# Twelve heads of the later two layers gathered by products with 0/1 matrices, with the attention lead reordered

**Trace summary.** The page is one execution under the profiler, slowest core; times in us unless marked ns, Lnnn a source line. Parts: engine busy times, 40 slices in busy tenths (PEclk is TensorE's granted clock), DMA queues, the critical chain, the costliest instruction groups (busy, mean ns, idle before and its releaser), DMA issues.

```text
span 664.1 us, 8906 instructions; the slowest of 8 cores (656.4 to 664.1 us)
## 1 busy us (share of the span) xinstructions
PE 564.9 (85%) x3208; PEld 388.3 (58%) x3208; DVE 386.0 (58%) x1091; ACT 270.6 (41%) x431; POOL 184.3 (28%) x175
## 2 busy tenths in 40 slices
PE   4768699999999999999998974488999998577887
PEld 2445344446666776877877762343545686464567
DVE  5579576844256658666677367486733444467331
ACT  6502245434324527255072143034773642215733
POOL 3400123000014705538174140003321351203513
PEclk9969899989999999999998996598999999879989
DMA  7561931102330202506223002636120430632100
GB/s 180 169 179 46 236 94 34 49 1 72 99 91 0 73 9 72 152 4 186 74 69 103 2 19 63 193 92 129 46 75 0 130 97 20 179 98 78 33 1 20
DMA packets 28747, 54.26 MB, mean 82 GB/s; under 512 B 3578, under 2 KB 15262, under 8 KB 28702
## 3 DMA queue, kind: packets, MB, share of 16 engines
q1 hardware_dynamic: 27676, 51.97, 28.8%
q10 hardware_dynamic: 1026, 1.71, 0.9%
HBM read 45.47 MB, written 7.37 MB: 80 GB/s over the span
## 4 chain that ended last, share of the span: by engine, by line
PE 58%; DVE 18%; DMA 10%; ACT 7%; issue 3%; SPq 2%; POOL 0%; ACTq 0%; DVEq 0%
PE ps L591 6%; PE ps L571 4%; DVE mx L1505 4%; PE ps L858 4%; PE ps L478 4%; DMA kT<-parts 4%; PE ps L538 4%; PE ps L479 3%; PE ps L480 3%; PE ps L860 3%; PE ps L859 3%; PE ps L622 3%; DMA qT<-xhat 3%; PE ps L564 3%; PE ps L482 2%
## 5 line engine op out<-in xcount | busy, mean ns | idle before, releaser
L1340 ACT ACTIVATE pT<-ps 128x512 f32<-128x512 f32 x160 | 90.6, 599 | 101.0 <-PE ps L571 96.5
L1505 DVE TENSOR_REDUCE mx<-ps 128x1 f32<-128x512 f32 x160 | 103.8, 683 | 43.3 <-PE ps L538 42.1
L1167 POOL TENSOR_TENSOR w_l<-stage,w_h 128x1152 fp32r<-128x1152 f32 (+1 forms) x21 | 49.9, 2382 | 191.0 <-ACT w_h L1285 191.0
L1173 POOL TENSOR_TENSOR hid_l<-hid,hid_h 128x512 fp32r<-128x512 f32 (+1 forms) x54 | 68.7, 1273 | 100.8 <-ACT hid_h L1378 100.0
L538 PE MATMUL ps<-kT,qT 128*128 128x512 f32 x160 | 67.8, 458 | 25.9 <-DMA kT<-parts 23.0
L571 PE MATMUL ps<-qT,kT 128*128 128x512 f32 (+1 forms) x192 | 67.3, 392 | 8.2 <-DMA qT<-xhat 7.2
L858 PE MATMUL ps<-w_h,hid_h 128*128 128x288 f32 x198 | 64.1, 324 | 1.1 <-DVE w_l L1478 1.1
L1376 ACT ACTIVATE hid<-ps,b 128x512 f32<-128x512 f32 (+1 forms) x54 | 35.1, 650 | 65.0 <-PE ps L482 64.7
L859 PE MATMUL ps<-w_l,hid_h 128*128 128x288 f32 x198 | 59.5, 300 | 0.0
L860 PE MATMUL ps<-w_h,hid_l 128*128 128x288 f32 x198 | 59.4, 300 | 0.0
L591 PE MATMUL ps<-pT,vals 128*32 128x512 f32 (+1 forms) x384 | 54.4, 546 | 1.9 <-ACT pT L1340 1.5
(11 more groups left out here) (256 smaller groups left out, 1050.7 us busy)
## 6 DMA issues: line engine op xcount, KB each, us to landing
stage<-in_L_w SPq DMA_DIRECT2D x24, 576.0 KB, 4.2
mod_columns<-in_mod_columns SPq DMA_DIRECT2D x6, 864.0 KB, 8.1
kT<-parts SPq DMA_DIRECT2D x12, 288.0 KB
stage<-in_L_w_qkv SPq DMA_DIRECT2D x6, 432.0 KB, 3.1
stage<-in_L_w SPq DMA_DIRECT2D x6, 432.0 KB, 4.4
qT<-parts SPq DMA_DIRECT2D x8, 288.0 KB
stage<-in_w_skew SPq DMA_DIRECT2D x6, 384.0 KB, 3.7
mod_gate<-in_mod_gate SPq DMA_DIRECT2D x6, 324.0 KB, 10.1
```

Of the source, the lines that this page charges most:

```text
L1173: gp.tensor_tensor(hid_l[:, m, 0:n], hid[m % 3][:, 0:n], hid_h[:, m, 0:n].bitcast(F32), ALU.subtract).then_inc(*sig("hidden_low", (l, e, m)))
L1340: run(pT[:, step % 2, j * N:(j + 1) * N], bank, ACT.Exp, scale=SCALE).then_inc(*read(l, "S", beat))
L1505: v.tensor_reduce(mx[g % 2][:, t * G + j:t * G + j + 1], bank, AX_X, ALU.max).then_inc(*read(l, "M", k))
```

**Old kernel.**

- time, median of 3 runs: 669.05 us (667.54 to 670.0)
- the profiled execution: its time; span of its slowest core: 665.9 us; 664.1 us
- PE busy, DVE busy, ACT busy: 564.9, 386.0, 270.6 us
- exponential, ScalarE, 128x512 (L1340): 599 ns each
- high part of a chunk, ScalarE (L1295): 0.70 us
- low part of a chunk, VectorE (L1488): 0.76 us
- values of one token tile kept, VectorE (L1498): 0.46 us
- first tile product, idle before it <- DMA `kT<-parts`: 23.0 us in 3 times, the longest 15.2
- first score products of a group, idle before <- DMA `qT<-xhat`: 7.2 us in 4 times

**Task.**

```
for layer in (L0, L2, L3):                # 512 tokens, 288 channels, 16 heads of 18
    h = ln(x) * (1 + scale_a) + shift_a   # shift, scale, gate from silu(cond) @ w_mod
    q, k, v = split(h @ w_qkv + b_qkv)    # in L2 q and k are normalised per head
    o = softmax(q @ k.T / sqrt(18)) @ v
    x = x + gate_a * (o @ w_proj + b_proj)
    h = ln(x) * (1 + scale_m) + shift_m
    x = x + gate_m * mlp(h)               # L0: 4 experts, top 2; then MLPs 288 -> 1152 -> 288
    # between L0 and L2: x += (z @ expm(A) - z) @ U.T, z = x @ U, U = qr(P)
```

**Change tried.** In layers 1 and 2 (`LOCAL`) the heads of group 0 of q and groups 0 and 1 of k, twelve in all, no longer go to DRAM. GpSimd builds a table of 0/1 columns (`choice`, in the memory of `w2_l`) ahead of the attention; TensorE multiplies it with the high and low parts, two to four products for a head of k and two for one of q (`head_chosen`), and ScalarE copies the result into `kT` and `qT`, with the rows of ones as a bias (`chosen_kept`). Later groups still take the DRAM trip; groups 2 and 3 of k are loaded only after the first maxima have landed. The exponential's table is fetched ahead of the high parts. In layer 2 chunk 3 is projected between the first heads and chunk 4 behind the sixth tile, with their low parts behind the fourth and sixth tile. Values of two of the four token tiles move into the first beats, and the mods of layers 1 and 2 into beats 40 to 46 and 22 to 28; layer 2's attention mods move from beat 44 to beat 51 of layer 1, and their columns are loaded behind three weight pieces. In all layers the chunks now hold k's groups 0 and 1 ahead of q's group 0; layer 0 is otherwise as before.

```diff
-GROUPS = (("q", 0), ("k", 0), ("k", 1), ("q", 1), ("k", 2), ("k", 3), ("q", 2), ("q", 3))
+LOCAL = (False, True, True)
+GROUPS = (("k", 0), ("k", 1), ("q", 0), ("q", 1), ("k", 2), ("k", 3), ("q", 2), ("q", 3))
...
-MODS_FROM = (None, 49, None, None, 44, None)
+MODS_FROM = (None, 49, None, (1, 40, 1), 51, (2, 22, 1))
+SELECTED = (("k", 0), ("k", 1), ("q", 0))
+KEPT = 7 * G
 
 
...
             slots.setdefault(("beat", p // 4, MODS_FROM[p] + 2 * part), []).insert(0, ("mods", (p, part)))
-        for p, slot in ((3, ("bounce", 1)), (5, ("bounce", 2))):
-            put(slot, "mods", (p, part))
+        for p in (3, 5):
+            l, first_beat, step = MODS_FROM[p]
+            if LOCAL[l]:
+                slots.setdefault(("beat", l, first_beat + step * part), []).insert(0, ("mods", (p, part)))
+            else:
+                put(("bounce", l), "mods", (p, part))
     return slots
 
...
+def chosen_at(w, g, h, low):
+
+    if w == "q":
+        return 5 * G + 2 * h + low
+    if chunk_of("k", 0, h)[0] == chunk_of("k", 1, h)[0]:
+        return 4 * h + 2 * low + g
+    return 4 * h + 2 * low + 5 * g
+
+
...
-def values_at(l):
+def values_at(l, kind, i):
 
     per = NQ[l] // P * G
-    return [per // 4 + t * per // 8 for t in range(TB)]
+    if not LOCAL[l]:
+        places = [("tile", per // 4 + t * per // 8) for t in range(TB)]
+    elif l == 1:
+        places = [("tile", 9), ("tile", 12), ("beat", 0), ("beat", 2)]
+    else:
+        places = [("tile", 4), ("tile", 6), ("beat", 0), ("beat", 1)]
+    return [t for t in range(TB) if places[t] == (kind, i)]
 
...
+        chosen = w2_l[:, :, :].rearrange("p m n -> p (m n)")[0:CHUNK_HEADS * HD, 0:KEPT * D]
...
 
-        def stored(i, kind, part):
+        def high_store(l, i):
+
+            return f"high_part_sent_{i}" if LOCAL[l] and i < 2 else f"high_part_stored_{i}"
+
+        def stored(l, i, kind, part):
 
             rows, runs = chunk_rows(i), {}
             for row in range(rows.start, rows.stop):
-                w = GROUPS[row // (G * HD)][0]
-                runs.setdefault(w, []).append(row)
+                w, g = GROUPS[row // (G * HD)]
+                if not (LOCAL[l] and (w, g) in SELECTED):
+                    runs.setdefault(w, []).append(row)
             for w, run in runs.items():
...
 
+            def head_chosen(l, w, h):
+
+                n = N if w == "k" else NQ[l]
+                bank = open_bank(pe, (l, "chosen", w, h), 0 if w == "k" else 1)
+                pieces = [chunk_of(w, g, h)[0] for g in ((0, 1) if w == "k" else (0,))]
+                if h == 0 and w == "k":
+                    pe.wait_ge(*on("choice_made", l))
+                for i in pieces:
+                    pe.wait_ge(*on("high_part", (l, i)))
+                    wait_read(pe, l, "QK", i)
+                together = len(pieces) == 2 and pieces[0] == pieces[1]
+                for half, i in enumerate(pieces[0:1] if together else pieces):
+                    for low, part in enumerate((part_h[i], part_l[i])):
+                        a = D * (chosen_at(w, half, h, low) - half)
+                        width = D if w == "q" else 2 * D
+                        done = mmul(bank[0:width, 0:n], chosen[:, a:a + width], part[0:CHUNK_HEADS * HD, 0:n],
+                                    start=(low == half == 0), stop=(low == 1 and (together or i == pieces[-1])))
+                done.then_inc(*bank_filled((l, "chosen", w, h)))
+
             def max_scores(l, k):
-
                 qt = NQ[l] // P
                 g, (j, t) = k // (G * qt), divmod(k % (G * qt), qt)
                 bank = open_bank(pe, (l, "M", k), (4, 5, HH_BANK if l else 2)[k % 3])
+                if g == 0 and t == 0 and LOCAL[l]:
+                    for w in "kq":
+                        wait_read(pe, l, "chosen", w, j)
                 if k % (G * qt) == 0:
-                    for other in (f"q{g}", f"k{g}", f"k{g ^ 1}"):
-                        pe.wait_ge(*on(f"heads_loaded_{other}", l))
-                    if g == 0:
+                    for w, other in (("q", g), ("k", g), ("k", g ^ 1)):
+                        if not (LOCAL[l] and (w, other) in SELECTED):
+                            pe.wait_ge(*on(f"heads_loaded_{w}{other}", l))
+                    if g == (2 if LOCAL[l] else 0):
                         pe.wait_ge(*(on("ones_loaded", l) if l else on("ones_written")))
                 mmul(bank, qT[:, g, j, t * P:(t + 1) * P], kT[:, g // 2, j, :],
                      start=True, stop=True).then_inc(*bank_filled((l, "M", k)))
...
+            def chunk(l, i):
+                if l != 1:
+                    project_qk(l, i)
+
+            def chosen_heads(l, h):
+                head_chosen(l, "k", h)
+                head_chosen(l, "q", h)
+
+            def behind_tile(l, k):
+
+                qt = NQ[l] // P
+                if k == 2 * qt - 1:
+                    chosen_heads(l, 2)
+                    max_rows(l, 0, 0)
+                if k == 3 * qt - 1:
+                    chunk(l, 4)
+                    chosen_heads(l, 3)
+
             def attention(l):
                 nb = beats(l)
                 per = nb // NG
-                if l != 1:
-                    for i in range(CHUNKS):
-                        project_qk(l, i)
+                if LOCAL[l]:
+                    for i in range(3):
+                        chunk(l, i)
                         if l == 0 and i:
                             side("start", i - 1)
-                if l == 0:
-                    mods(0, MOD_PARTS - 1)
-                side("bounce", l)
+                    chosen_heads(l, 0)
+                    chunk(l, 3)
+                    chosen_heads(l, 1)
+                else:
+                    for i in range(CHUNKS):
+                        chunk(l, i)
+                        if l == 0 and i:
+                            side("start", i - 1)
+                    if l == 0:
+                        mods(0, MOD_PARTS - 1)
+                    side("bounce", l)
                 for k in range(tiles_until(l, -1)):
                     max_scores(l, k)
-                    if k in values_at(l):
-                        t = values_at(l).index(k)
+                    for t in values_at(l, "tile", k):
                         project_rows(l, "V", t)
-                    if k == NQ[l] // P * G // 2:
+                    if not LOCAL[l] and k == NQ[l] // P * G // 2:
                         max_rows(l, 0, 0)
                     if l == 0:
                         side("max", k)
+                    if LOCAL[l]:
+                        behind_tile(l, k)
                 for beat in range(nb):
                     scores(l, beat)
                     for k in range(tiles_until(l, beat - 1), tiles_until(l, beat)):
                         max_scores(l, k)
+                    for t in values_at(l, "beat", beat):
+                        project_rows(l, "V", t)
                     if l == 0 and beat >= DENSE_FROM:
                         product_for_nobody(beat)
                     q = G * NQ[l] // N
...
+                if not LOCAL[l]:
+                    for i in range(2):
+                        store_low(l, i)
+                    for w, g in GROUPS[0:3]:
+                        load_heads(l, w, g)
+                for i in range(1 if LOCAL[l] else 2, CHUNKS):
+                    sp.wait_ge(*on("high_part", (l, i)))
+                    for dst, src in stored(l, i, 0, part_h[i]):
+                        sp.dma_start(dst, src).then_inc(*dma(high_store(l, i), (l, i)))
                     store_low(l, i)
-                for w, g in GROUPS[0:3]:
+                    if LOCAL[l] and i == 2:
+                        load_heads(l, "q", 1)
+                if LOCAL[l]:
+                    sp.wait_ge(*on("max_loaded_0", (l, 0)))
+                for w, g in GROUPS[4 if LOCAL[l] else 3:6]:
                     load_heads(l, w, g)
-                for i in range(2, CHUNKS):
-                    sp.wait_ge(*on("high_part", (l, i)))
-                    for dst, src in stored(i, 0, part_h[i]):
-                        sp.dma_start(dst, src).then_inc(*dma(f"high_part_stored_{i}", (l, i)))
-                    store_low(l, i)
-                for w, g in GROUPS[3:6]:
-                    load_heads(l, w, g)
-                sp.wait_ge(*on("max_loaded_0", (l, 0)))
+                if not LOCAL[l]:
+                    sp.wait_ge(*on("max_loaded_0", (l, 0)))
                 sp.wait_ge(*on("late_max_loaded", l))
                 for w, g in GROUPS[6:]:
                     load_heads(l, w, g)
...
+
+                chosen_heads = chosen.rearrange("p (i c) -> p i c", c=D)
+                gp.memset(chosen.bitcast(F32), 0.0).then_inc(*sig("choice_cleared", l))
+                pool.wait_ge(*on("choice_cleared", l))
+                if l == 0:
+                    pool.wait_ge(*on("first_constants_loaded"))
+                for w, g in SELECTED:
+                    for h in range(G):
```

(164 more changed lines are left out.)

**Predicted.** Bound by each attention's lead: TensorE waits for the heads' store and reload, then VectorE's maxima. Layer 1's 12 us plus layer 2's 7 or 8, say 20 us less, gave 649 us, range 641 to 659.

**Effect.** New time over old: 0.9768, so faster.

With the change the kernel takes 654.11 us where it took 670.0 on the same chip; the ratio is 0.9768, 95% interval 0.974 to 0.9797, some 15.5 us less. Two of the changed kernel's five executions, 681.8 and 686.1 us, fell in a slower state of one die at a lower granted clock; they are in the median of 654.11 and not in the ratio. The two profiled executions took 665.9 and 654.1 us.

What follows compares the result with a forecast made beforehand.

Steps and rivals of the forecast that it cites:

- 12 in layer 1: Layer 1's net gain: first beat 14 us earlier, 2 us taken back for mods and values inside dense beats.
- 7 or 8 in layer 2: Layer 2's net gain: about 8 us won up to the first exponential, 1 given back for the mods.
- under 1 lost in layer 0: Layer 0 as a whole: its time was to change by less than 1 us.
- 14 us won and 2 given back: Layer 1: first beat near 426 instead of 439.9, 14 us earlier, less 2 for mods and values in dense beats.
- the first beat: Layer 1 before the change: first tile starts at 424.7 us and the first beat at 439.9.
- the way from the first tile to the first beat: Layer 1 after the change: first tile near 411.5 us, then 15 tiles at 0.68 us each, first beat near 426.
- four products: Layer 1's lead: four products, with high parts, a low part and two ScalarE copies, precede a first tile near 411.5 us.
- The 2 us taken back for mods and values: Layer 1's beats: mods and values now inside dense beats cost 2 us of the 14 won.
- the first tile 7 us earlier: Layer 2's lead: three chunks, the choosing and two copies put the first tile near 573 us instead of 580.3.
- chunk 4's store: Layer 2: the first exponential still waits for this store, chunk 4 being projected behind the sixth tile; start near 585 us.
- What is given back: Layer 2: 1 us of about 8 won is lost again to the mods.
- the way to end slower: Later layers: late k groups 2, 3 and q group 2, and mods awaiting columns, stall beyond the gain: 675 us; slower 0.03.

**Why the prediction came out in size but not in its terms.**

**Direction and mechanism held.** The prediction said that the DRAM trip of the first twelve heads stood ahead of each later attention and that picking them by products would take it away. With the new order but no products the kernel took 667.3 us beside 668.6; with products in layer 1 alone 0.985 of before; in both layers 0.9768. The main cause of the 15.5 us is that trip: the way from the last normalisation to the first tile fell from 42.5 to 32.9 us in layer 1 and from 22.8 to 13.9 in layer 2, as means of eight cores. The forecast was 20 us less: 12 in layer 1, 7 or 8 in layer 2, under 1 lost in layer 0. The stages show 8.1 won, 5.9 won and 1.5 lost. They add up to 12.5 us and not to 15.5, since the profiled execution of the kernel before took only 665.9 us.

**Layer 1 was put too high: 14 us won and 2 given back, against 9.3 and 1.2.** Four things were wrong in it.

First, the score product at 439.9 us in the chain was taken for the first beat. It was a later one; the first score product and the first exponential of that core, before the change, stand elsewhere in the trace:

```profile
L571 PE MATMUL ps<-qT,kT x64: 387/410/628, 436.9 to 502.4; 128*128 128x512 f32 x64
```

```profile
L1340 ACT ACTIVATE pT<-ps x64: 589/599/628, 437.5 to 502.9; 128x512 f32<-128x512 f32 x64
```

A chain shows only the steps that ended last, so its first line of an operation need not be the operation's first instance: its first score product had started at 436.9, 3 us earlier.

Second, the way from the first tile to the first beat in the changed kernel was put at 14.5 us (411.5 to 426). Its own terms, 15 maxima of 0.68 us, two low parts and two value copies, add up to 12.6, and 12.6 were measured as the mean to the first score product. These 2 us too many took back two of the three that the misreading had given. That was luck: in truth this way grew by 0.3 us and didn't shrink by 0.7.

Third, four products were put ahead of the first tile. The program puts those of head 1 there too, eight in 4.05 us, so that the tile came 6.0 us behind the transposes and not 4.7. The clock is in it as well: from 407 to 420 us, with TensorE busy 8.4 of 13 us, the granted clock was 0.50, and the eight took 0.51 us each; some 8 us later, at 1.00, four such products took 0.24 us each.

Fourth, the table was taken as free on GpSimd. Its memset held the last normalisation for 1.67 us in place of 0.43, on every core and in both layers; with the table begun later, 1.7 us came off layer 1's lead, 1.2 of them by that instruction. The Trainium skill, page "SBUF — State Buffer", section "Who interferes with whom", says that a `tensor_scalar` can enter a mode that takes the port pair shared with GpSimd, and that the one that issues first holds the pair for its whole instruction while the other is blocked. The trace agrees: memset from 385.82 for 1.59 us, normalisation from 385.91 for 1.67.

The first two errors come to 1 us together, the third to 1.3; the way up to the transposes grew by 2.0 in the mean of eight cores (24.7 to 26.7), the 1.2 included. That makes 4.3 of the 4.7 us.

The 2 us taken back for mods and values in the beats look too high beside 1.2, but the new order alone had made layer 1's beats 2.5 us shorter (63.3 to 60.8). Against that run the changed kernel's are 2.8 us longer, so this price was rather too low.

**Layer 2 was named rightly and came out close.** The prediction had the first tile 7 us earlier and measured were 8.9. It had the first exponential wait for chunk 4's store, and ScalarE did stand 2.2 us on it. It wrote about 8 us up to the first exponential, where its own 591.6 and 585 give 6.6; measured were 8.6. Not seen was that the place of the value projections keeps that store early. With all four among the first tiles, three of them ahead of chunk 4 in place of one, the first exponential came 4.7 us later and the time was 0.9869 of before; 2.3 us of that stretch TensorE waited for a bank that chunk 3 still held.

**What is given back was put too low in layer 2: 1 us against 2.7.** The mods' products moved from TensorE's idle time into beats it fills, six in 1.72 us on the chain. With them back in the lead, layer 2's beats fell by 2.0 us and its lead grew by 2.6, so the place in the beats is still no worse. In layer 1's lead the same six took 3.26 us at a granted clock of 0.50.

**Of the way to end slower, two waits appeared, and both were small.** TensorE waited for no load of k's later groups. It did stand 2.3 us (core 3; 1.6 to 2.5 over the cores) before the first tile of the third group, whose q heads are loaded only behind the late maxima, and VectorE 7.0 us for mod columns in layer 1's beats. Loading q's heads earlier removed the 2.3 us and gained nothing: layer 2's beats went from 41.2 to 42.4 us. The gap had run beside VectorE's split of the maxima, which takes 2.5 us while GpSimd works and 0.17 otherwise, and TensorE then waited 2.6 us for that split. Behind the 7.0 us of VectorE, TensorE waited 0.6. And layer 1's beats were 63.6 us in all, 61.9 with the mods ahead of the first tile, so mods and columns together cost 1.7 there at most.

**Layer 0 was said to change by under 1 us.** Its beats went from 118.2 to 120.2 us, and 120.3 with the order alone; over all the stages up to layer 1 the loss is 1.5. What differs is ScalarE's wait for the first staged weights, 7.3 to 9.9 us over the cores before and 7.3 to 11.5 after. The runs of the changed forms range from 119.0 to 121.3, so it may belong to the new order of the heads or to the meeting of the cores' loads; which, stays open. There is one profile of the kernel before.

**What to carry to other kernels.**

Moving a rearrangement from a DRAM trip to products with a 0/1 matrix pays for as much of the trip as stood in a wait, and the wait must be measured from the true first instance of what comes behind it, not from the line that a chain of waits happens to show. Each thing that had been hidden in that wait, here mods and values, has to be priced again in its new place, at the clock granted there: the same product took 0.51 us in one place and 0.24 in another. Where one engine works in order, what is put ahead of the last store or the last small product can matter more than what it costs itself. And removing a wait gains nothing when another of the same length runs beside it.

**What the runs showed of the hardware.**

- A GpSimd memset of 126x1792 made a VectorE operation of 128x288 beside it last 1.67 us in place of 0.43, and the wait shows as VectorE's busy time, not as idle time; nothing in VectorE's list of waits names it. It was so on all eight cores in both later layers.
- The same happens to a VectorE operation on 128x8 elements with two inputs in SBUF: 2.53 us beside a GpSimd subtraction of 2.61 us, where others of its line take 0.16 to 0.18. The Trainium skill, page "SBUF — State Buffer", section "Who interferes with whom", says that a VectorE instruction with two inputs in SBUF contends with a GpSimd instruction that reads SBUF. The trace agrees: GpSimd from 581.10 to 583.71 us, VectorE from 581.21 to 583.74.
- Where TensorE was busy 8.4 of 13 us in layer 1's lead, its granted clock was 0.50, and products took twice the time that they took some 8 us later at 1.00: 0.51 against 0.24 us each.
